# Two rotation-table buffers in the first phase, and row statistics two row tiles ahead of their turning

**Profiler page.** One profiled execution on the slowest core, in us unless ns is written; L12 is line 12 of the kernel. 1 busy time (PEld: TensorE's weight loads), 2 busy tenths in 40 slices (PEclk: granted clock), 3 DMA queues, 4 the chain that ended last, 5 costly groups with the idle time before them and its releaser, 6 DMA issues.

```text
span 3279.3 us, 59936 instructions; the slowest of 8 cores (3251.4 to 3279.3 us)
## 1 busy us (share of the span) xinstructions
PE 3141.7 (96%) x21248; PEld 1747.9 (53%) x21248; DVE 1794.1 (55%) x3308; ACT 1371.5 (42%) x2054; POOL 164.8 (5%) x349
## 2 busy tenths in 40 slices
PE   5799999999799999999988989999999999999999
PEld 2355555566456667676665544444444444444444
DVE  4555558887588878887787743434353535300000
ACT  3233147767477767676676642222222222100000
POOL 1111000000000000000000000000000000000000
PEclk9899999999899999999999999999999999999999
DMA  9767454556657777558545325444444444556654
GB/s 235 205 209 218 109 134 110 126 120 144 97 101 174 175 171 185 153 137 203 157 103 134 113 72 85 77 76 75 76 77 77 78 78 77 103 85 121 129 104 95
DMA packets 277681, 409.73 MB, mean 125 GB/s; under 512 B 163728, under 2 KB 200592, under 8 KB 263056
## 3 DMA queue, kind: packets, MB, share of 16 engines
q1 hardware_dynamic: 245136, 271.67, 31.2%
q0 software_dynamic: 32256, 134.23, 24.9%
HBM read 431.52 MB, written 74.97 MB: 154 GB/s over the span
## 4 chain that ended last, share of the span: by engine, by line
PE 86%; DMA 4%; DVE 4%; issue 3%; ACT 3%; POOL 0%; SPq 0%; DVEq 0%; ACTq 0%; POOLq 0%
PE psf L577 27%; PE psf L607 13%; PE psf L423 13%; PE psf L545 6%; PE psf L430 6%; PE psf L439 6%; PE pss L514 5%; PE psb L528 4%; PE psf L452 3%; DMA PTd<-P 2%; ACT PT L885 1%; DVE bnst L627 1%; DMA wreg<-wv 1%; PE psb L391 1%; DVE negm L758 1%
## 5 line engine op out<-in xcount | busy, mean ns | idle before, releaser
L577 PE MATMUL psf<-lnT,ring 128*128 128x512 bf16 x4096 | 887.2, 380 | 1.5 <-ACT lnT L858 1.5
L758 DVE TENSOR_REDUCE negm<-pss 128x1 f32<-128x1024 f32 x512 | 624.3, 1221 | 210.8 <-PE pss L514 207.7
L894 ACT ACTIVATE P<-pss,negm 128x1024 bf16<-128x1024 f32 x512 | 569.8, 1113 | 308.8 <-DVE negm L758 265.9
L577 PEld LDWEIGHTS psf<-lnT,ring 128*128 128x128 bf16 x4096 | 401.3, 98 | 486.6 <-issue 5.5
L423 PE MATMUL psf<-lnT,wreg 128*128 128x512 bf16 x2560 | 604.0, 381 | 1.7 <-ACT lnT L837 1.4
L885 ACT ACTIVATE PT<-psb 128x1024 bf16<-128x1024 bf16 x384 | 392.1, 1021 | 145.5 <-PE psb L528 142.1
L607 PE MATMUL psf<-ring,hT 128*128 128x512 bf16 x2048 | 442.2, 379 | 0.0
L423 PEld LDWEIGHTS psf<-lnT,wreg 128*128 128x128 bf16 x2560 | 240.8, 98 | 242.9 <-issue 9.6
L514 PE MATMUL pss<-K,Q 128*128 128x512 bf16 x1024 | 305.6, 380 | 39.5 <-ACT P L894 38.4
L607 PEld LDWEIGHTS psf<-ring,hT 128*128 128x128 bf16 x2048 | 200.4, 98 | 241.6
L780 DVE TENSOR_TENSOR mag<-mag,psf 128x512 f32<-128x512 f32 x128 | 87.8, 686 | 379.1 <-PE psf L577 379.1
(11 more groups left out here) (78 smaller groups left out, 2218.3 us busy)
## 6 DMA issues: line engine op xcount, KB each, us to landing
lnT<-s_ln SPq DMA_DIRECT2D x24, 2048.0 KB, 10.1
xin<-x SPq DMA_DIRECT2D x32, 1024.0 KB, 9.7
ring<-wg POOLq DMA_DIRECT2D x64, 512.0 KB, 5.1
ring<-wu POOLq DMA_DIRECT2D x64, 512.0 KB, 5.1
ring<-wd POOLq DMA_DIRECT2D x64, 512.0 KB, 5.7
tab<-tab SPq DMA_DIRECT2D x40, 512.0 KB, 5.2
s_ln<-lnT SPq DMA_DIRECT2D x8, 2048.0 KB, 13.2
s_k<-kq SPq DMA_DIRECT2D x64, 256.0 KB, 4.3
```

Of the source, the lines that this page charges most:

```text
L577: i = pe.matmul(m.bf[acc][:, :], m.ring[k % RING][:, hc * 128:(hc + 1) * 128], m.lnT[rh][:, hc * 512:(hc + 1) * 512], start=(hc == 0), sto ...
L758: v.tensor_reduce(m.negm[u % 4][:, c:c + 1], m.bs[n % 2][:, :], AX.X, ALU.max, negate=True).then_inc(s.v_max, 1)
L894: a.activation(out=m.P[n % 4][:, :], in_=m.bs[n % 2][:, :], func=AF.Exp, bias=m.negm[u % 4][:, c:c + 1], scale=1.0, accum_out=m.lsum[u % 4 ...
```

**Starting point.**

- measured time: 3289.0 us, median of 3 runs (3284.76 to 3604.34)
- profiled execution: 3281.54 us; span of its slowest core 3279.3 us (the eight: 3251.4 to 3279.3 us)
- TensorE busy (matmuls): 3141.7 us, 96%
- VectorE busy: 1794.1 us, 55%
- ScalarE busy: 1371.5 us, 42%
- DMA: 409.73 MB, mean 125 GB/s

**Reference program.**

```
def _layernorm(x, axis=-1, eps=1e-5):
    m = jnp.mean(x, axis=axis, keepdims=True)
    v = jnp.var(x, axis=axis, keepdims=True)
    return (x - m) / jnp.sqrt(v + eps)
...
        xq = _rope_apply((x @ wq.T).reshape(b, s, h, hd), cos, sin)
        xk = _rope_apply((x @ wk.T).reshape(b, s, h, hd), cos, sin)
        xv = (x @ wv.T).reshape(b, s, h, hd)
        scores = jnp.einsum('bqhd,bkhd->bhqk', xq, xk) / sqrt(hd)
        probs = jax.nn.softmax(scores, axis=-1)
        out = jnp.einsum('bhqk,bkhd->bqhd', probs, xv).reshape(b, s, d)
        return out @ wo.T
...
        h = silu(x @ w_gate) * (x @ w_up)
        h_sparse = _sparsify_2to4(h)      # the two largest magnitudes of each four
        return h_sparse @ w_down
...
    x = x + _L0_attn_ref(_layernorm(x), wq, wk, wv, wo)
    x = x + _L0_ffn_ref(_layernorm(x), w_gate, w_up, w_down)
```

**Modification.**

`tab` becomes two buffers, used by the first phase's blocks in turn, with a semaphore each; the second lies where `PTd` lies, which only the later attention uses. In the first phase block b's table is loaded once block b-2 has rotated its last tile; block 1's is issued before `load_x(8)`. Later blocks use buffer 0 alone. The statistics of row tile j+2, not j+1, follow the turning of row tile j on VectorE, and GpSimd's order follows. ScalarE's program (normalising one row tile ahead) and the `xin` buffers stay.

```diff
@@ class Mem
-        self.tab = at("tab", 1024, F32, r0 + 12288)
+        self.tab = [at(f"tab{i}", 1024, F32, r0 + 12288 + 4096 * i) for i in range(2)]
@@ class Sems
-        self.tab_ld = one("tab_ld")
+        self.tab_ld = many("tab_ld", 2)
@@
+def table_of(gb):
+    if gb < NBLK:
+        return gb % 2, gb // 2 + 1
+    return 0, NBLK // 2 + gb - NBLK + 1
@@ vector_program, rotate
-        co, si = m.tab[:, 0:512], m.tab[:, 512:1024]
+        half, nth = table_of(gb)
+        co, si = m.tab[half][:, 0:512], m.tab[half][:, 512:1024]
...
-                v.wait_ge(s.tab_ld, 16 * (gb + 1))
+                v.wait_ge(s.tab_ld[half], 16 * nth)
@@ vector_program
             if k == 3:
                 stats(4)
+                stats(5)
             if k in spots:
                 j = spots[k]
                 put_rows(j)
-                if j + 1 < NT:
-                    stats(j + 1)
+                if j + 2 < NT:
+                    stats(j + 2)
@@ sync_program
     def load_tab(gb):
-        if gb >= 1:
-            sp.wait_ge(s.v_kq, PL.pairs_done[PL.kq_last[gb - 1]])
+        half, nth = table_of(gb)
+        if nth >= 2:
+            sp.wait_ge(s.v_kq, PL.pairs_done[PL.kq_last[gb - (2 if gb < NBLK else 1)]])
         b = ORDER[gb // NBLK][gb % NBLK]
-        sp.dma_start(out=m.tab[:, :].rearrange("p (z c) -> p z c", z=2),
-                     in_=d.tab[:, :, b * 512:(b + 1) * 512]).then_inc(s.tab_ld, 16)
+        sp.dma_start(out=m.tab[half][:, :].rearrange("p (z c) -> p z c", z=2),
+                     in_=d.tab[:, :, b * 512:(b + 1) * 512]).then_inc(s.tab_ld[half], 16)
@@
     for j in range(4, 8):
         load_x(j)
+    load_tab(1)
     load_x(8)
@@
-                if j == PL.kq_last[PL.tiles[j].gb]:
-                    load_tab(PL.tiles[j].gb + 1)
+                if j == PL.kq_last[PL.tiles[j].gb] and PL.tiles[j].gb + 2 < NBLK:
+                    load_tab(PL.tiles[j].gb + 2)
+                if j == PL.kq_last[NBLK - 1]:
+                    load_tab(NBLK)
@@ pool_program
     row_stats(4)
+    row_stats(5)
     for b in range(NBLK - 1):
         for i in range(4):
-            if 4 * (b + 1) + i + 1 < NT:
-                row_stats(4 * (b + 1) + i + 1)
+            if 4 * (b + 1) + i + 2 < NT:
+                row_stats(4 * (b + 1) + i + 2)
```

**Estimate beforehand.** The prediction took TensorE to bound the first phase nearly everywhere, with 27.8 us lost in nine waits for row tiles. It summed 13.4 + 11 + 4 = 28 us, so 3289 - 28 = 3261 us, range 3248 to 3281 us.

**After the run.** Faster: a run takes 0.52% less time than it did.

The kernel with the change takes 3267.2 us (median), the kernel before, run beside it, 3288.06 us. The ratio is 0.9948, 95% interval 0.9928 to 0.9967: 0.0052 of 3288 are 17 us, interval 11 to 24 us. Both medians are over all 20 runs of a kernel, but the ratio compares only the runs in which neither die ran slow (14 of the change), so it is not the quotient of the two medians.

What follows compares the result with a forecast made beforehand.

Steps and rivals of the forecast that it cites:

- The second table buffer takes a wait of 13.4 us away: First phase, block 2's table, issued after block 0's last rotation with two buffers: all 13.4 us of TensorE's wait go.
- Statistics two row tiles ahead take the waits of block 0 away, 14.4 us in all: First phase, mostly block 0: statistics two ahead leave the chain before normalising; of 14.4 us in eight waits, 11 us go.
- 3 us stay or turn into a wait for x: First phase: of the other eight waits' 14.4 us, 3 us kept for what stays or becomes a wait for x.
- 4 us of low clock come back: First phase: after a wait the clock is low, 16 matmuls 5.36 against 3.62 us; some 4 us come back.
- The parts add up: First phase: the savings sum as 13.4 + 11 + 4 = 28 us, on every core alike.
- The way to the other side: VectorE, in order, stands for x with copies behind it: First phase, DMA engines 0.97 busy: several waits as long as the table's cost about 40 us, time about 3300 us.
- Later phases keep the gain: After the first phase: later phases follow TensorE and should keep the 28 us saved.

**Why the prediction was right in direction and range, and too large in size.**

The prediction was 3261 us, range 3248 to 3281 us, 28 us less than before; 3267.2 us and 17 us (11 to 24) were measured. The main cause of the gain is that TensorE no longer waits in two places of the first phase: 13.40 us for the rotation table of block 2, and 12.1 us before row tiles 4 to 8 (core 1). The main cause of its being 17 and not 28 us is a new wait of about 12 us for the load of row tile 9 (9.7 to 12.7 us on the six cores with an undisturbed clock).

- *The second table buffer takes a wait of 13.4 us away.* Right, and slightly too large for "every core alike": on the eight cores the wait had been 10.9 to 13.5 us, mean 12.1. The table of block 2 was issued at 57.77 us instead of 125.88 us, and row tile 13 was turned without a wait. With the two tables alone the first phase ended 13.2 us earlier (431.6 against 444.8 us, mean of eight cores) and the kernel took 0.9962 of the time before.
- *Statistics two row tiles ahead take the waits of block 0 away, 14.4 us in all.* Right: 12.1 of the 14.4 us stood before row tiles 4 to 8, and 0.45 us of them were left; row tile 8 was turned at 73.01 us instead of 90.14 us on core 1. The other 2.3 us, before row tiles 9 to 11, went too, but there the new wait came.
- *3 us stay or turn into a wait for x.* This is the step that failed: the term was sized without asking when each x lands. On core 1 it was a wait of 11.67 us at row tile 9 and 2.6 us of low clock after it (16 transposes in 1.86 us instead of 1.05, 16 matmuls in 5.37 us instead of 3.62). All waits of this kind fell on core 1 from 27.8 to 12.1 us and not to 3. The load landed at 85.6 us, and before the change at 84.4 us although issued 5.4 us later: the earlier statistics moved its issue, but not its landing. VectorE had needed it 7 us after it landed, so row tile 9 could come only 5.8 us earlier, with row tile 8 17.1 us earlier. With the 2 MB store of block 0's rows left out it landed 13.3 us after its issue instead of 26.0 us, the wait was gone, and the first phase ended 12.9 us earlier still (413.2 against 426.1 us). The Trainium skill, in "DMA: Bandwidth & Descriptors", section "Queues, rings and completion order", says that each DMA engine takes up the descriptors of one ring in ring order; the trace agrees as far as it goes, since on this queue the store, issued at 55.69 us, landed at 71.1 us, the table, issued at 57.77 us, at 82.7 us, and this load, issued at 59.60 us, at 85.6 us, in the order of issue. Whether it waited for the bytes ahead of it or only for its share of busy engines was not told apart, and a weight load of 1 MB on GpSimd's queue, in flight from 66.04 to 83.2 us, was taken away in no run.
- *4 us of low clock come back.* They did come back where waits went (16 matmuls at row tile 13 in 3.62 us instead of 5.36): on core 1 some 6 us in all, 3.4 at row tiles 5 and 7 and 2.5 at row tile 13. But 2.6 us were lost again behind the new wait, so 3.4 us are the net.
- *The parts add up.* They do not. With the statistics alone the first phase ended 11.3 us earlier, with the tables alone 13.2 us, with both 18.7 us and not 24.5. The table's wait had been so long for TensorE partly because the next row tile's statistics stood behind it on VectorE; with them taken earlier and one table buffer, 6.25 us instead of 13.40 us of it reached TensorE (core 1), so both parts had claimed the same 6 or 7 us.
- *The way to the other side: VectorE, in order, stands for x with copies behind it.* It did stand, 15.69 us, but once, and the order was harmless: with the copy put ahead of the statistics the wait at row tile 9 was still 10.33 us on the same core and the first phase ended at 426.3 us. With the order changed, the load still set the time.
- *Later phases keep the gain.* Right: 18.7 us at the end of the first phase; at the end of the kernel 18.3 us in the mean over the cores, and 17 us on the slowest.

**What to carry to other kernels.**

Before summing waits that a deeper lookahead removes, set each load's landing beside the moment at which the faster schedule will need it. Here the busy share of the DMA engines was 0.97 before and 1.00 after, a load issued 5.4 us earlier did not land earlier, and the slack that it had had, 7 us, bounded what could be gained in front of it. Two changes that shorten the same stall from its two ends are worth less than their sum (18.7 against 24.5 us here). And a store of 2 MB issued ahead of a load that TensorE needs cost 12.9 us of the first phase here, by one execution without it; whether a later place for the store would be free was not tried, and the turning of row tile 8 waits for this store.

**What the runs showed of the hardware.**

Some cores ran part of the first phase at a granted clock of about 0.81, without any wait of TensorE in the stretch. Of core 5 after:

```profile
150.00:200.00 50.00, 50.00 (x262) 26.10 (x261) 20.11 (x35) 12.60 (x12) 4.83 (x13) 0.81 0.60 187
200.00:250.00 50.00, 50.00 (x272) 26.56 (x270) 21.90 (x38) 15.60 (x14) 4.83 (x13) 0.81 0.61 184
```

A row tile's stretch of 11.3 us takes 13.7 us there, and its first score comes at 460.9 us against 424.0 to 428.4 us on the undisturbed cores, about 35 us. It showed on cores 4 and 5 in the profiled execution of the change and on cores 2 to 5 in that of the kernel with the statistics alone, not in those of the kernel before and of the three other kernels. Of the compared runs, four of the six with the statistics alone show it too (some core's mean clock below 0.988), one of 14 of the change, none of 8 with the tables alone and none of 15 before. In the kernel with the statistics alone it hides most of the 11.3 us, hence its ratio of 0.9996: those four took 3288.22 to 3296.67 us, the other two 3275.41 and 3281.75 us. Why it comes, and whether the denser work before it has a part in it, stays open.

A full share of the DMA engines did not mean one rate. On core 1 after, in the five stretches of 5 us from 60 to 85 us, the share was about 1 (0.98 to 1.11) while the rate went from 190 to 431 GB/s.
